# One graph-attention and FFN kernel: TensorE's heads written out in line, and one more pair of tiles without a second mask

## The chip, the cores and the metric

The kernel runs on one core of a Trainium2 chip. Its time is the device time of one execution in microseconds (us); before the change the median of three runs is 955.82 us (954.5 to 958.43). One further execution was profiled, and all rows below come from that one.

## The reference, cut to what matters

A graph-attention layer over 2048 nodes with 16 heads of 32 columns, and a mixture FFN behind it, each added to its input:

```python
seq    = (layernorm(x) @ W_seq).reshape(2048, 16, 32)
scores = score1[:, :, None] + score2[:, None, :]          # 16 x 2048 x 2048
attn   = softmax(leaky_relu(scores, 0.2) + (1 - adj) * -65500)
hidden = einsum('hij,jhd->ihd', attn, seq)
x = x + elu(hidden @ W_out + b_out)
x = x + ffn(layernorm(x))                                 # entmax gates, two CP-factored layers, gelu
```

Only the part from `scores` to `hidden` is touched by the change.

## The kernel before, in words

Everything runs in one launch with an instruction program of its own for each engine; semaphores alone order the engines against each other. There are three stages: the projection of x and the making of the edge bytes (up to about 105 us of the span), attention (to about 576 us), and the output projection with the FFN (to the end).

Attention needs no exponential per edge. The leaky ReLU has two slopes, so exp of a score splits into a factor of the row and a factor of the column, and which of the two slopes holds is one sign per edge. So a head is two masked sums: for each of 16 tiles of 128 neighbours j, a mask "edge and sum below zero" and a mask "edge and sum above zero", as fp8 bytes, are the stationary operands of TensorE, and the weighted values of the tile (`vals`, 33 columns, each cut into three bf16 parts, so 99 columns a side) are the moving ones.

The work of one head goes round as follows.

- ScalarE (L671) writes `signs`, the sign bytes of one tile against 2048 nodes; 14 of the 16 tiles of a head are its own. VectorE makes those of tiles 3 and 11 (L940).
- VectorE takes the tiles in pairs, called groups here (8 groups of 2 tiles to a head, `cut_pair`). In six groups it makes both masks: edges and signs (L960), then edges xor that mask (L963). In the other two, the edge groups (before: groups 3 and 7, tiles 6, 7, 14, 15), it makes the first mask only (L957).
- TensorE (`group`) passes each group over 8 PSUM banks, 2 tiles by 2 blocks of nodes a bank, which makes 32 steps of two matmuls. In a group with both masks each step is two matmuls of 99 columns (L1385, L1386). In an edge group the first mask meets the values of both sides at once (198 columns, L1389), and the raw edge bytes meet the values of the upper side (99 columns, L1391). There the edge bytes are negative and the upper weights are turned in sign beforehand (L992, L993).
- When the last group of a head has passed a bank, VectorE empties that bank (L971, eight times), then makes the row's scale (L977 to L983), and GpSimd scales and adds (`combine`, L552, L555) and weighs the values of a later head (L524).

The order on VectorE is written out: groups 2 to 7 of a head with the split of the next head's values (L931, L933) after group 6, then groups 0 and 1 of the next head, then the emptying of the banks. The masks lie in a ring of 8 tiles, so VectorE may be four groups ahead of TensorE, and the signs in a ring of 8 tiles, so ScalarE may be eight tiles ahead of VectorE. GpSimd starts `combine` when the xor masks of the next head's first groups are done (`emptying_starts`, L563: a count of finished xor masks up to group 1).

TensorE's program holds two heads (the value buffers alternate) inside a hardware loop of eight passes (L1397). The programs of VectorE, ScalarE and GpSimd loop over two heads in the same way.

Of the kernel before, what the change touches and what calls it, by code (L numbers as in the profile page):

```python
# [32 lines left out]
def gat_ffn(nc, x, adj_t, w_seq, a1, a2, w_out, b_out, proj, c1, win1, wout1_t, c2, win2, wout2_t, out):  # L33
    N, D = x.shape
    DH = a1.shape[0]
    H = D // DH
# [19 lines left out]
    NG = T // GROUP  # L56
# [8 lines left out]
    N_ACT, N_DVE = len(act_tiles), len(SIGN_ON_DVE)  # L65


    EDGE_FIRST, EDGE_STEP = 3, 4
    edge_groups = list(range(EDGE_FIRST, NG, EDGE_STEP))
    edge_tiles = [j for j in range(T) if j // GROUP in edge_groups]  # L70
    pos_groups = [g for g in range(NG) if g not in edge_groups]
# [2 lines left out]
    def up_to(tiles, j):  # L74

        return sum(k <= j for k in tiles)
# [3 lines left out]
    with ExitStack() as ctx:  # L80
# [436 lines left out]
        def upper_half(words):  # L517

            return words.bitcast(BF16)[..., 1::2]
# [302 lines left out]
        def _(dve):  # L822
# [302 lines left out]
            def ent_norm(part):  # L1125

                e, _, col = views(part)
                dve.wait_ge(u_ready, (1, C)[part])
                u = u_sb[:, ENT_TILES[part][0]:ENT_TILES[part][-1] + 1, :]
                step(nc.vector.tensor_reduce(col["sum"], u, AX.X, ALU.add))  # L1130
                step(nc.vector.tensor_scalar(col["mean"], col["sum"], 1.0 / E, None, ALU.mult))
                step(nc.vector.tensor_tensor(e["z"], u, over_e(col["mean"]), ALU.subtract))
                step(nc.vector.tensor_tensor(e["sq"], e["z"], e["z"], ALU.mult))
                step(nc.vector.tensor_reduce(col["sum"], e["sq"], AX.X, ALU.add))
                nc.vector.tensor_scalar(col["var"], col["sum"], 1.0 / E, EPS, ALU.mult, ALU.add).then_inc(var_ready, 1)

            def ent_sort(part):

                e, _, col = views(part)
                dve.wait_ge(var_std_ready, part + 1)  # L1140
                step(nc.vector.reciprocal(col["rstd"], col["std"]))
                step(nc.vector.tensor_tensor(e["z"], e["z"], over_e(col["rstd"]), ALU.mult))
                step(nc.vector.tensor_scalar(e["z"], e["z"], 0.5, None, ALU.mult))
                step(nc.vector.tensor_reduce(col["max"], e["z"], AX.X, ALU.max))
                step(nc.vector.tensor_tensor(e["z"], e["z"], over_e(col["max"]), ALU.subtract))

                for t in range(len(ENT_TILES[part])):
                    i = nc.vector.max(e["sorted"][:, t, 0:8], e["z"][:, t, :])
                step(i)
                for t in range(len(ENT_TILES[part])):  # L1150
                    i = nc.vector.match_replace(e["rest"][:, t, :], e["sorted"][:, t, 0:8], e["z"][:, t, :], -1e30)
                step(i)
                for t in range(len(ENT_TILES[part])):
                    i = nc.vector.max(e["sorted"][:, t, 8:16], e["rest"][:, t, :])
                step(i)
# [16 lines left out]
            def ent_values(part):  # L1172

                e, _, col = views(part)
                dve.wait_ge(root_ready, part + 1)
                step(nc.vector.tensor_tensor(e["tau"], e["mean"], e["root"], ALU.subtract))
                step(nc.vector.tensor_tensor(e["sq"], e["tau"], e["sorted"], ALU.is_le))
                step(nc.vector.tensor_reduce(col["support"], e["sq"], AX.X, ALU.add))
                step(nc.vector.tensor_tensor(e["pick"], over_t(k_row[:], part), over_e(col["support"]), ALU.is_equal))
                step(nc.vector.tensor_tensor(e["pick"], e["pick"], e["tau"], ALU.mult))  # L1180
                step(nc.vector.tensor_reduce(col["tau"], e["pick"], AX.X, ALU.add))
                step(nc.vector.tensor_tensor(e["z"], e["z"], over_e(col["tau"]), ALU.subtract))
                step(nc.vector.tensor_scalar(e["z"], e["z"], 0.0, None, ALU.max))
                step(nc.vector.tensor_tensor(e["a"], e["z"], e["z"], ALU.mult))
                a = a_all[:, ENT_TILES[part][0]:ENT_TILES[part][-1] + 1, :]
                step(nc.vector.tensor_copy(a[:, :, 0:E], e["a"]))
                step(nc.vector.tensor_copy(a[:, :, 2 * E:3 * E], e["a"]))
                nc.vector.tensor_tensor(a[:, :, E:2 * E], e["a"], a[:, :, 0:E].bitcast(F32), ALU.subtract).then_inc(a_ready, 1)
# [121 lines left out]
        def _(pe):  # L1310
# [51 lines left out]
            def side(i, j, s):  # L1362
                return upper_half(vals[i][:, j, s].rearrange("p a d -> p (a d)"))

            def group(h, i, g):
                js = range(g * GROUP, (g + 1) * GROUP)
                if g == 0:
                    pe.wait_ge(vals_ready, h + 1)
                pe.wait_ge(neg_cut, SIGNS + T * h + js[-1] + 1)
                if g in pos_groups:  # L1370
                    pe.wait_ge(pos_cut, N_POS * h + up_to(pos_groups, g))
                for b in range(BANKS):
                    if g == 0:
                        pe.wait_ge(bank_free, BANKS * h + b + 1)
                    if g == 0 or b == 0:
                        pe.sem_inc(pe_passed_waits)
                    for j in js:
                        for q in range(Q_PER_BANK):
                            n = slice((b * Q_PER_BANK + q) * P, (b * Q_PER_BANK + q + 1) * P)
                            first, last = j == 0 and q == 0, j == T - 1  # L1380
                            below, above = (psum[b][:, (q * 2 + s) * SIDE:(q * 2 + s + 1) * SIDE] for s in range(2))
                            both = psum[b][:, q * 2 * SIDE:(q + 1) * 2 * SIDE]
                            neg = masks[:, j % RING, 0, n].bitcast(F8)
                            if g in pos_groups:
                                mm(below, neg, side(i, j, 0), start=first, stop=last, skip_group_check=True)  # L1385
                                m = mm(above, masks[:, j % RING, 1, n].bitcast(F8), side(i, j, 1), start=False,  # L1386
                                       stop=last, skip_group_check=True)
                            else:
                                mm(both, neg, upper_half(vals[i][:, j].rearrange("p s a d -> p (s a d)")),  # L1389
                                   start=first, stop=last, skip_group_check=True)  # L1390
                                m = mm(above, edges[:, j, n].bitcast(F8), side(i, j, 1), start=False,  # L1391
                                       stop=last, skip_group_check=True)
                    m.then_inc(bank_passed, 1)

            pe.sem_inc(bank_passed, GROUPS_FREE * BANKS)
            pe.wait_ge(seq_ready, 2 + T)
            with pe.Fori(0, H // 2) as hp:  # L1397
                for i in range(2):
                    for g in range(NG):
                        group(2 * hp + i, i, g)  # L1400


            def turn_h(t, i, saved):
# [212 lines left out]
```

## Time and profile before

| | before |
|---|---|
| median of three runs | 955.82 us |
| the profiled execution's own time | 950.49 us |
| its span, first to last instruction | 947.8 us |
| TensorE matmul, weight load busy | 854.2, 769.8 us |
| VectorE, ScalarE, GpSimd busy | 702.5, 594.0, 127.9 us |
| mean granted TensorE clock | 0.948 of full speed |

The span is 2.7 us shorter than the profiled execution's own time, which is in turn 5.3 us below the median. Matmuls are pipelined, so the profile's duration of one (0.21 us) is longer than the distance from one start to the next; the distance between starts is what TensorE spends. A granted clock of 1.0 is 2.4 GHz, 0.5 is 1.2 GHz; a stretch between shows both levels in it.

### The profile page before, as it was taken

The page shows a single profiled execution, that of the slowest core. Times are in us where ns is not written, and L with a number is a line of the kernel's source. Part 1 is how long each engine was busy: PE and PEld are TensorE (multiplying, and loading weights), DVE is VectorE, ACT ScalarE, POOL GpSimd, SP SyncE. Part 2 cuts the span into 40 slices and gives each one's busy share as a digit, 9 for nine tenths or more (in the row PEclk, how much of TensorE's full clock was granted, in tenths as well). Part 3 has the DMA queues.
Part 4 walks back from the last instruction along what each step waited for, and adds up shares of the span by engine and source line. Part 5 has one row for each costly group of instructions (what it writes and reads, how often), then busy time and mean ns, then how long its engine had stood idle before and what let it go on. Part 6 is the DMA issues. An engine that isn't in the chain of part 4 may idle for free.

```text
span 947.8 us, 24882 instructions
## 1 busy us (share of the span) xinstructions
PE 854.2 (90%) x10064; PEld 769.8 (81%) x10064; DVE 702.5 (74%) x1021; ACT 594.0 (63%) x464; POOL 127.9 (13%) x91
## 2 busy tenths in 40 slices
PE   2899499898999989899898997899788999999996
PEld 2788399898999989899898985677566778787875
DVE  5543789999999999999999994766754755554633
ACT  1466899999899898998989951555342322212120
POOL 4000100122210222202222060320131000000000
PEclk9899699999999999999999997999788999999998
DMA  8376211001111011110111105331110001000001
GB/s 311 133 253 239 91 47 47 24 27 47 47 47 47 3 48 46 47 48 2 48 47 48 47 4 183 111 134 55 56 45 0 1 1 45 1 33 11 22 23 44
DMA packets 20104, 59.54 MB, mean 63 GB/s; under 512 B 2945, under 2 KB 5601, under 8 KB 16162
## 3 DMA queue, kind: packets, MB, share of 16 engines
q1 hardware_dynamic: 20002, 57.98, 17.0%
q8 instruction: 89, 1.46, 0.6%
q14 instruction: 13, 0.11, 0.0%
HBM read 49.45 MB, written 4.33 MB: 57 GB/s over the span
## 4 chain that ended last, share of the span: by engine, by line
PE 72%; DVE 12%; issue 7%; ACT 6%; DMA 1%; DVEq 0%; ACTq 0%; SPq 0%
PE bank L1386 13%; PE bank L1385 13%; PE bank L1555 9%; PE bank L1542 9%; PE bank L1389 6%; ACT signs L671 4%; PE bank L1416 4%; PE bank L1328 3%; DVE sums L971 3%; PE bank L1391 3%; PE bank L1450 3%; PE bank L1524 2%; DVE masks L960 2%; PE bank L1333 1%; PE bank L1460 1%
## 5 line engine op out<-in xcount | busy, mean ns | idle before, releaser
L671 ACT ACTIVATE signs<-s_bc,s 128x2048 int8<-128x2048 f32 x224 | 425.8, 1988 | 31.7 <-DVE masks L960 28.9
L1385 PE MATMUL bank<-vals,masks 128*128 128x99 bf16 x3072 | 307.7, 211 | 36.3 <-issue 19.9
L1385 PEld LDWEIGHTS bank<-vals,masks 128*128 128x128 fp8e4 x3072 | 299.7, 101 | 38.6 <-issue 38.2
L1386 PE MATMUL bank<-vals,masks 128*128 128x99 bf16 x3072 | 307.8, 213 | 0.0
L1386 PEld LDWEIGHTS bank<-vals,masks 128*128 128x128 fp8e4 x3072 | 298.8, 98 | 0.0
L1389 PE MATMUL bank<-vals,masks 128*128 128x198 bf16 x1024 | 142.8, 250 | 0.0
L1391 PE MATMUL bank<-vals,edges 128*128 128x99 bf16 x1024 | 141.5, 208 | 0.0
L960 DVE TENSOR_TENSOR masks<-edges,signs 128x1024 int32<-128x1024 int32 x96 | 120.3, 1253 | 9.1 <-ACT signs L671 8.1
L801 ACT ACTIVATE h_full<-bank 128x512 f32<-128x512 f32 x64 | 38.3, 598 | 140.4 <-PE bank L1542 135.1
L963 DVE TENSOR_TENSOR masks<-edges,masks 128x1024 int32<-128x1024 int32 x96 | 121.2, 1263 | 3.3
L1389 PEld LDWEIGHTS bank<-vals,masks 128*128 128x128 fp8e4 x1024 | 98.9, 97 | 0.0
L1391 PEld LDWEIGHTS bank<-vals,edges 128*128 128x128 fp8e4 x1024 | 98.3, 96 | 0.0
L1542 PE MATMUL bank<-z_parts,wout_hi 128*128 128x512 f32 (+1 forms) x256 | 89.9, 397 | 2.1 <-DVE z_parts L1235 2.1
L1262 DVE CAST hr_hi<-h_full 128x512 fp32r<-128x512 f32 x64 | 27.2, 425 | 67.9 <-ACT h_full L801 67.9
L552 POOL TENSOR_TENSOR sums<-sums,scale_n 128x1024 f32<-128x1024 f32 x15 | 29.6, 1976 | 329.1 <-DVE masks L963 326.4
L971 DVE TENSOR_REDUCE sums<-bank 128x132 f32<-128x396 f32 x128 | 65.9, 564 | 6.0 <-PE bank L1391 6.0
L1542 PEld LDWEIGHTS bank<-z_parts,wout_hi 128*128 128x128 f32 x256 | 48.2, 188 | 15.4 <-issue 6.0
L1555 PE MATMUL bank<-hr_hi,win_hi 128*128 128x512 f32 x128 | 50.4, 394 | 3.2 <-DVE hr_lo L1264 3.2
L1555 PE MATMUL bank<-hr_lo,win_hi 128*128 128x512 f32 x128 | 50.3, 393 | 0.0
L1555 PE MATMUL bank<-hr_hi,win_lo 128*128 128x512 f32 x128 | 50.3, 393 | 0.0
L1542 PE MATMUL bank<-z_parts,wout_lo 128*128 128x512 f32 (+1 forms) x128 | 49.8, 389 | 0.0
L940 DVE TENSOR_SCALAR signs<-s_bc,neg_s 128x2048 int8<-128x2048 f32 x32 | 41.0, 1281 | 8.7 <-PE bank L1386 7.5
(191 smaller groups left out, 1262.8 us busy)
## 6 DMA issues: line engine op xcount, KB each, us to landing
adj_stage<-in_adj_dram SPq DMA_DIRECT2D x16, 1024.0 KB, 4.8
s_bc<-s_rows SPq DMA_DIRECT2D x14, 1024.0 KB, 5.1
rows<-in_x_dram SPq DMA_DIRECT2D x4, 1024.0 KB, 11.9
x<-in_x_dram SPq DMA_DIRECT2D x4, 1024.0 KB, 6.8
hq<-rows SPq DMA_DIRECT2D x16, 256.0 KB, 2.7
out_dram<-out_rows SPq DMA_DIRECT2D x16, 256.0 KB, 2.0
stage<-in_L_ffn_Win_dram SPq DMA_DIRECT2D x5, 512.0 KB, 3.4
stage<-in_L_ffn_Wout_dram SPq DMA_DIRECT2D x5, 512.0 KB, 3.4
```

The lines of the kernel that those rows point to most:

```text
L671: nc.scalar.activation(signs[:, j % SIGNS, :], s1_bc[i][:], ACT.Sign, bias=s12[:, j, bass.ds(H + h, 1)]).then_inc(signs_act, 1)
L801: nc.scalar.activation(h_full[o % 2][:], psum[1 + o % 3][:, :], ACT.Gelu).then_inc(h_full_ready, 1)
L940: nc.vector.tensor_scalar(signs[:, j % SIGNS, :], s1_bc[i][:], neg_s2[:, j, bass.ds(h, 1)], EDGE, ALU.is_lt, ALU.mult).then_inc(signs_dve, 1)
L960: nc.vector.tensor_tensor(below, edge, sign, ALU.bitwise_and).then_inc(neg_cut, GROUP)
L963: nc.vector.tensor_tensor(masks[:, ring, 1, :].bitcast(I32), edges[:, pair, :].bitcast(I32), masks[:, ring, 0, :].bitcast(I32), ALU.bitwis ...
L971: nc.vector.tensor_reduce(sums[i][:, b * Q_PER_BANK:(b + 1) * Q_PER_BANK].rearrange("p q s d -> p (q s) d"), psum[b][:, 0:2 * Q_PER_BANK * ...
L1385: mm(below, neg, side(i, j, 0), start=first, stop=last, skip_group_check=True)
L1386: m = mm(above, masks[:, j % RING, 1, n].bitcast(F8), side(i, j, 1), start=False, stop=last, skip_group_check=True)
L1389: mm(both, neg, upper_half(vals[i][:, j].rearrange("p s a d -> p (s a d)")), start=first, stop=last, skip_group_check=True)
L1391: m = mm(above, edges[:, j, n].bitcast(F8), side(i, j, 1), start=False, stop=last, skip_group_check=True)
L1542: m = mm(psum[1 + o % 3][:, :], left[l][:, k, o * P:(o + 1) * P], z1[s][:, k, :], start=(k == 0 and l == s), stop=(k == KR - 1 and s == 1))
L1555: m = mm(psum[4 + r][:, :], left[l][:, o, r * P:(r + 1) * P], right[s][:], start=(o == 0 and l == s), stop=(o == KO - 1 and s == 1))
```

## The change

TensorE's loop over eight passes of two heads becomes 16 heads one behind the other in its program, with constants where the loop had registers. And the edge groups go from groups 3 and 7 to groups 1, 4 and 7, so tiles 2, 3, 8, 9, 14 and 15 have no second mask.

```diff
-    EDGE_FIRST, EDGE_STEP = 3, 4
+    EDGE_FIRST, EDGE_STEP = 1, 3
     edge_groups = list(range(EDGE_FIRST, NG, EDGE_STEP))
     edge_tiles = [j for j in range(T) if j // GROUP in edge_groups]
     pos_groups = [g for g in range(NG) if g not in edge_groups]
...
             pe.sem_inc(bank_passed, GROUPS_FREE * BANKS)
             pe.wait_ge(seq_ready, 2 + T)
-            with pe.Fori(0, H // 2) as hp:
-                for i in range(2):
-                    for g in range(NG):
-                        group(2 * hp + i, i, g)
+            for h in range(H):
+                for g in range(NG):
+                    group(h, h % 2, g)
```

What hangs on `edge_groups` moves with it: the scale of the edge bytes (L642), the weights turned in sign (L992, now three groups), the choice in `cut_pair` and in `group`, and the counts of xor masks. The count that `emptying_starts` waits for goes up to group 1, and group 1 is now an edge group, so GpSimd is released by the xor mask of group 0.

## Rows read from the trace of the kernel before

**Rows 1.** The page, the chain that ended last: shares of the span.
```profile
PE 72%; DVE 12%; issue 7%; ACT 6%; DMA 1%; DVEq 0%; ACTq 0%; SPq 0%
PE bank L1386 13%; PE bank L1385 13%; PE bank L1555 9%; PE bank L1542 9%; PE bank L1389 6%; ACT signs L671 4%; PE bank L1416 4%; PE bank L1328 3%; DVE sums L971 3%; PE bank L1391 3%; PE bank L1450 3%; PE bank L1524 2%; DVE masks L960 2%; PE bank L1333 1%; PE bank L1460 1%
```

**Rows 2.** Waits: engine, line <- releaser: us in total, times, longest.
```profile
ACT signs L671 <- DVE masks L960: 28.9, 13, 3.6
PE bank L1385 <- issue: 19.9, 7, 3.0
DVE masks L960 <- ACT signs L671: 8.1, 11, 2.1
```

**Rows 3.** Windows: length, busy (instructions) by engine, granted clock, DMA share, GB/s.
```profile
core 0: us, PE busy (x) PEld busy (x) DVE busy (x) ACT busy (x) POOL busy (x), PEclk, DMA share, GB/s
228.13:286.36 58.23, 55.37 (x1025) 55.21 (x1026) 55.06 (x61) 53.23 (x29) 10.21 (x9) 0.97 0.12 39
283.34:286.34 3.00, 0.14 (x4) 0.03 (x2) 2.87 (x5) 3.00 (x3) 2.97 (x3) 0.90 0.00 0
286.36:289.78 3.42, 3.42 (x48) 3.42 (x49) 2.83 (x6) 1.99 (x2) 0.17 (x1) 0.59 0.02 5
289.78:340.00 50.22, 50.22 (x959) 50.22 (x957) 47.85 (x49) 46.74 (x26) 5.70 (x5) 1.00 0.12 44
```

**Rows 4.** Timeline of TensorE at two starts of a head, without and with the jump.
```profile
256.30 0.21 PE L1385 MATMUL bank<-vals,masks 128*128 128x99 bf16 x1
259.36 0.21 PE L1385 MATMUL bank<-vals,masks 128*128 128x99 bf16 x1
...
283.27 0.21 PE L1391 MATMUL bank<-vals,edges 128*128 128x99 bf16 x1
286.34 0.24 PE L1385 MATMUL bank<-vals,masks 128*128 128x99 bf16 x1 [2.86 <-issue]
...
290.57 0.21 PE L1385 MATMUL bank<-vals,masks 128*128 128x99 bf16 x1
```

**Rows 5.** Timeline of TensorE: first matmuls of groups 3, 4, 5 and 7.
```profile
265.49 0.25 PE L1389 MATMUL bank<-vals,masks 128*128 128x198 bf16 x1
269.86 0.21 PE L1385 MATMUL bank<-vals,masks 128*128 128x99 bf16 x1
272.89 0.21 PE L1385 MATMUL bank<-vals,masks 128*128 128x99 bf16 x1
278.97 0.25 PE L1389 MATMUL bank<-vals,masks 128*128 128x198 bf16 x1
```

**Rows 6.** Timeline of VectorE over one head, cut to what is used.
```profile
259.53 1.23 DVE L960 TENSOR_TENSOR masks<-edges,signs 128x1024 int32<-128x1024 int32 x1
260.79 1.23 DVE L963 TENSOR_TENSOR masks<-edges,masks 128x1024 int32<-128x1024 int32 x1
261.93 1.22 DVE L957 SCALAR_TENSOR_TENSOR masks<-edges,signs 128x1024 int32<-128x1024 int32 x1
263.07 1.28 DVE L940 TENSOR_SCALAR signs<-s_bc,neg_s 128x2048 int8<-128x2048 f32 x1
...
281.03 3.90 DVE L971 TENSOR_REDUCE sums<-bank 128x132 f32<-128x396 f32 x8
285.06 1.34 DVE L977 TENSOR_TENSOR den<-sums,row_scale 128x32 f32<-128x32 f32 x1
...
287.58 1.23 DVE L960 TENSOR_TENSOR masks<-edges,signs 128x1024 int32<-128x1024 int32 x1 [0.45 <-ACT signs L671]
```

**Rows 7.** Timeline of ScalarE over one head.
```profile
260.89 26.62 ACT L671 ACTIVATE signs<-s_bc,s 128x2048 int8<-128x2048 f32 x14 [3.56 <-DVE masks L960]
```

**Rows 8.** Timeline of GpSimd: one steady head, then the last head.
```profile
281.27 1.92 POOL L552 TENSOR_TENSOR sums<-sums,scale_n 128x1024 f32<-128x1024 f32 x1 [22.41 <-DVE masks L963]
...
548.43 2.84 POOL L552 TENSOR_TENSOR sums<-sums,scale_n 128x1024 f32<-128x1024 f32 x1 [2.72 <-DVE scale_n L983]
```

**Rows 9.** Timeline of VectorE beside it in the last head.
```profile
548.27 1.23 DVE L960 TENSOR_TENSOR masks<-edges,signs 128x1024 int32<-128x1024 int32 x1
549.53 2.82 DVE L963 TENSOR_TENSOR masks<-edges,masks 128x1024 int32<-128x1024 int32 x1
```

**Rows 10.** Windows: second head's first group, and the whole last head.
```profile
138.77:142.46 3.69, 3.69 (x68) 3.28 (x66) 3.52 (x9) 3.69 (x3) 2.12 (x2) 1.00 0.00 0
...
546.62:576.41 29.79, 27.49 (x515) 27.00 (x512) 26.01 (x24) 11.16 (x8) 13.77 (x6) 1.00 0.22 73
```

**Rows 11.** DMA queues, 286.4 to 341.5 us: packets, MB, share.
```profile
q8 instruction: 10, 0.16, 1.2%
```

## The prediction

> **What bounds the kernel now.** I read the chain of waits first: 72% of the span is TensorE, and the largest lines are those of attention; behind TensorE, VectorE and "issue" are left [rows 1]. "Issue" is time in which the engine waited for nothing that the profile shows, so the table of waits comes next: TensorE sits idle before L1385 for 19.9 us in seven pieces with no releaser, while ScalarE's longest wait there is for VectorE (28.9 us) and VectorE waits for ScalarE only 8.1 us [rows 2]. L1385 is the first matmul of a head, and seven is the number of jumps back in a loop of eight passes. Then the windows, to see what surrounds one such piece. One pass of two heads takes 58.23 us, of which TensorE is busy 55.37; in the 3 us ahead of the next pass it does nothing, the 3.42 us after that run at a mean granted clock of 0.59, that is mostly at 1.2 GHz, and from there on TensorE is busy 50.22 of 50.22 us at 2.4 GHz [rows 3]. So in attention TensorE is the bound wherever it is not held by the jump. The other two engines are close behind: VectorE needs 28.05 us from group 2 of one head to group 2 of the next, with 0.45 us of waiting at its end [rows 6], and ScalarE 26.62 us for 14 tiles [rows 7].
>
> **The loop written out.** From the last matmul of a pass to the first of the next there are 3.07 us [rows 4]; an ordinary distance is 0.05, so 3.02 are lost, where the profile says 2.86 idle. The seven together are 19.9 us idle [rows 2]; with the same 0.16 us each for the tail of the pipeline that makes 21.0 us. After the jump group 0 takes 286.34 to 290.57, 4.23 us; without a jump it takes 256.30 to 259.36, 3.06 us [rows 4]. The 1.17 us between them are the half clock of that stretch [rows 3]: seven times, 8.2 us. A head boundary inside the loop body (the one at 256.30) has neither. Straight code has no jump, so I take the whole 29.2 us as gone. What is late next is the question of the covers below. What the jump might still cost elsewhere is nothing: the exit of the loop goes, too, but there TensorE waits for the hidden rows anyway.
>
> **The third edge group.** Its price is on TensorE. A group with both masks takes 269.86 to 272.89, 3.03 us; an edge group 265.49 to 269.86, 4.37 us, and the last one of a head 278.97 to 283.27 and one more step of 0.05, 4.35 or a little less [rows 4, 5]. The difference is 1.28 to 1.34; I take 1.32, for 16 heads 21.1 us, all of it on the path as long as TensorE is the bound. A head is then (58.23 - 3.02 - 1.17) / 2 = 27.0 us without jump, and 28.3 with the third edge group.
>
> On VectorE it takes away one of two instructions: a pair with both masks takes 259.53 to 261.93, 2.40 us, one with a single mask 261.93 to 263.07, 1.14 us [rows 6]. So VectorE's head shrinks from 28.05 to 26.8 us. That is worth nothing by itself while TensorE takes 28.3, but it is the cover of the first part: with the jumps alone taken out, TensorE would need 27.0 and VectorE 27.6 to 28.05 us a head, and VectorE would have been the bound. The new head leaves 1.5 us of room on VectorE and 1.7 us on ScalarE (26.62 against 28.3). If the room on VectorE were gone, every microsecond a head would cost some 15 us.
>
> The tightest date is the start of a head. VectorE empties the banks behind TensorE and comes to group 2 only at 259.53, when TensorE has been in the head since 256.30; both masks are ready at 261.93 to 262.0, 5.7 us into the head [rows 4, 6]. TensorE comes to group 2 after groups 0 and 1, so at 6.1 us now, and at 3.06 + 4.37 = 7.4 us with group 1 an edge group. The date becomes easier.
>
> **GpSimd's release moves by a group.** Now L552 starts at 281.27, just behind the xor of group 1, beside L971, which runs its eight pieces in 3.90 us undisturbed [rows 6, 8]. After the change the xor of group 0 releases it, and VectorE's next instruction is L957 on group 1, with two operands in SBUF. What the two do to each other stands in the last head: L552 issued 0.16 us into an L960 takes 2.84 us instead of 1.92, L960 keeps its 1.23, and the L963 behind it takes 2.82 instead of 1.23 [rows 8, 9]. So the one that came first runs and the other stands. VectorE issues the next mask about 0.08 us before the end of the one ahead, while L552 came 0.16 us after that end; so L957 is first, L552 waits about 1 us and lands beside L971, where it is today. Cost: nothing as I take it; if it went the other way, 1.9 us of VectorE per head, and a little below nothing is excluded, as GpSimd is waited for by no one here.
>
> The Trainium skill ("SBUF — State Buffer", "Who interferes with whom") has this as a rule that speaks against the change: a VectorE instruction with two SBUF inputs and a GpSimd instruction that reads SBUF exclude each other for the whole instruction, whoever issues first. The trace agrees (2.84 against 1.92 us for L552). By the rule the result hangs on 0.2 us of order alone; with VectorE first the sum is as below, with GpSimd first it is the first rival's.
>
> **The ends of the stage.** The first group of head 1 takes 3.69 us instead of 3.06 [rows 10], because VectorE comes late to the banks; with 1.26 us less on VectorE and 1.3 us more on TensorE in head 0 that goes: -0.6 us (0 to -0.8). The last head takes 29.79 us with TensorE busy 27.49 [rows 10]: GpSimd's scaling and weight pieces hold up VectorE's masks there. The same work meets the same masks; group 3, then with two masks, meets it longer, group 4 with one shorter, and TensorE comes to both later. I take -0.6 us, between -2.3 (all idle time gone) and +1.0. One more group turned in sign at L993 is a fraction of a microsecond once.
>
> **Sum.** -29.2 + 21.1 - 0.6 - 0.6 = -9.3 us. For the profiled execution 950.49 - 9.3 = 941.2; its own time is 5.3 us below the median of the runs, so the median becomes 955.82 - 9.3 = 946.5 us. With the bounds (jumps 28.5 to 29.6, edge groups 20.5 to 21.4, ends) the sum lies between -11.9 and -6.3, 944 to 949.5.
>
> **Rivals.** First, VectorE becomes the bound because GpSimd gets in ahead of L957 in each head: 28.05 - 1.26 + 1.91 = 28.7 us against 28.3, 0.4 us a head more for 14 heads, 5.6 us: 952. For it: the issue times are 0.2 us apart. Against: L977 (1.34 us, against its small operands) already stands behind a GpSimd instruction and would stand less, and VectorE has 1.5 us of room before.
>
> Second, on the slower side: the gap is not the jump's but the instruction stream's, and returns in straight code every two heads. The code of a pass is fetched anew each time, ten packets with 0.16 MB in 55 us [rows 11], so the straight program needs as many, and each can come late. Price: 29.2 us stay while 21.1 are added, 946.5 + 29.2 = 975.7. It decides from the third gap of 4.2 us on, as 9.3 / 4.2 = 2.2. Against it: ten packets come in a pass in which TensorE has no gap at all [rows 3, 11], and the boundary at 256.30, as many instructions on, has none.
>
> Third, the last head and head 1 lose all their waits: 943.5 to 944.5, the good end of the sum.
>
> **How the numbers follow.** Forecast (944 to 949.5) 0.75; VectorE the bound 0.10 (950 to 954); gaps stay, one to all 0.06 (951 to 976); the good end and below 0.05; 0.04 for small troubles between 949.5 and 951. A measurement of this kernel tells about 0.5% from no change, so below 951.0 is faster and above 960.6 slower: faster 0.75 + 0.05 + 0.04 + a third of the first rival, 0.87; same 0.08; slower 0.05. The range that leaves out no more than 2 in 10 is 942.5 to 951.
>
> **What would show it.** Right: no idle time with the name "issue" before L1385; a granted clock of 1.0 from the first 6 us of attention to its end; 28.3 us from head to head; ScalarE and VectorE each waiting about 1.5 us a head for the engine behind; L957 still 1.2 us; attention from 109.4 to about 567. Wrong: TensorE waiting for masks at each head's group 1 or 2 (first rival), or a gap with a clock of 0.5 behind it every second head (second).

## The result, and the profile after

The changed kernel takes 942.35 us (942.1 to 943.1, four runs) beside 956.06 us for the kernel before: ratio 0.9856, interval 0.9834 to 0.9877, 13.7 us faster. A second set on another occasion gave 943.88 us beside 955.84 (0.9871, 0.9848 to 0.9895). Over all executions made here the median is 943.4 us after (10) and 955.3 us before (65), 11.9 us between them. The forecast was 946.5, with 944 to 949.5 as its main range and 942.5 to 951 as the wider one: the direction and the places were right, the gain was put at 9.3 us and was 12 to 14, and the first median lies 0.15 us under even the wider range.

The profiled execution of the changed kernel took 942.28 us, its span is 940.6 us. Its page, the chain that ended last, and three lines of its waits, which answer to [rows 1, 2]:

```profile
PE 84%; DVE 9%; DMA 2%; ACT 2%; issue 2%; SPq 1%; DVEq 0%; ACTq 0%
```

```profile
ACT signs L671 <- DVE masks L960: 16.8, 12, 2.1
DVE sums L971 <- PE bank L1391: 16.7, 15, 4.4
...
PE bank L1385 <- DVE masks L963: 14.6, 1, 14.6
```

TensorE's share of the chain rose from 72 to 84%, "issue" fell from 7 to 2%. The line "L1385 <- issue" is gone; the one wait that L1385 has left is the start of the stage. VectorE and ScalarE now wait for the engine behind them: VectorE about 1.1 us a head, ScalarE 1.6 (its 14 tiles still take 26.62 of 28.24 us). The forecast gave them 1.5 and 1.7. Windows of the changed kernel, one head and a bit, all of attention, and what lies behind (columns as in [rows 3]):

```profile
228.00:256.50 28.50, 28.50 (x519) 28.50 (x518) 27.05 (x30) 27.18 (x15) 6.04 (x4) 1.00 0.11 39
...
110.30:565.90 455.60, 453.42 (x8192) 453.17 (x8192) 422.34 (x454) 421.36 (x224) 97.86 (x62) 1.00 0.12 42
565.90:940.60 374.70, 340.62 (x1474) 267.74 (x1472) 207.10 (x441) 113.24 (x178) 27.96 (x18) 0.92 0.13 43
```

The same two windows of the profile that the prediction was made from:

```profile
109.44:576.40 466.96, 444.75 (x8192) 442.56 (x8192) 436.74 (x470) 421.44 (x224) 85.22 (x62) 0.97 0.11 41
576.40:947.80 371.40, 336.80 (x1472) 264.97 (x1472) 208.78 (x441) 113.21 (x178) 28.07 (x18) 0.93 0.13 43
```

Attention is 11.4 us shorter, TensorE idle for 2.2 of 455.6 us there, its clock at 2.4 GHz but for the start (granted 0.64 from 110.3 to 114.8 us, 1.00 from there on). The stages behind it, which the change doesn't touch, are 3.3 us longer in this pair of executions, and the start of attention is 0.9 us later. TensorE's timeline at the boundary that was a jump's in [rows 4], and two heads on:

```profile
281.08 0.21 PE L1391 MATMUL bank<-vals,edges 128*128 128x99 bf16 x1
281.13 0.21 PE L1385 MATMUL bank<-vals,masks 128*128 128x99 bf16 x1
...
337.60 0.21 PE L1385 MATMUL bank<-vals,masks 128*128 128x99 bf16 x1
```

Head follows head at the ordinary 0.05 us, and two heads take 56.47 us, 28.24 each (28.3 forecast). What VectorE does there, and GpSimd beside it, against [rows 6, 8]:

```profile
275.19 1.22 DVE L957 SCALAR_TENSOR_TENSOR masks<-edges,signs 128x1024 int32<-128x1024 int32 x1
277.52 4.37 DVE L971 TENSOR_REDUCE sums<-bank 128x132 f32<-128x396 f32 x8 [1.12 <-PE bank L1391]
282.03 1.52 DVE L977 TENSOR_TENSOR den<-sums,row_scale 128x32 f32<-128x32 f32 x1
```

```profile
275.43 2.75 POOL L552 TENSOR_TENSOR sums<-sums,scale_n 128x1024 f32<-128x1024 f32 x1 [20.02 <-DVE masks L963]
```

L957 was first by 0.24 us and keeps its 1.22; L552 stands behind it and takes 2.75 instead of 1.92. VectorE then waits 1.12 us for TensorE's first bank (0.65 in the next head). L977 takes 1.52 us here; the prediction expected it to stand less than its 1.34.

### The profile page after: what moved, and what is told of

Read it like the earlier page. It is cut to its first block, busy times and chain, and to the rows that moved or that the text cites. A ratio compares the mean times of both kernels' runs of the same rounds, so it can differ in the third digit from the quotient of the medians.

```text
span 940.6 us, 24484 instructions
## 1 busy us (share of the span) xinstructions
PE 867.6 (92%) x10064; PEld 783.8 (83%) x10064; DVE 685.8 (73%) x1005; ACT 594.0 (63%) x464; POOL 140.9 (15%) x91
## 3 DMA queue, kind: packets, MB, share of 16 engines
q1 hardware_dynamic: 20002, 57.98, 17.6%
HBM read 49.45 MB, written 4.33 MB: 57 GB/s over the span
## 4 chain that ended last, share of the span: by engine, by line
PE 84%; DVE 9%; DMA 2%; ACT 2%; issue 2%; SPq 1%; DVEq 0%; ACTq 0%
PE bank L1389 14%; PE bank L1386 13%; PE bank L1385 12%; PE bank L1541 9%; PE bank L1554 9%; PE bank L1391 7%; PE bank L1415 4%; PE bank L1328 3%; PE bank L1449 3%; PE bank L1523 2%; PE bank L1459 1%; PE bank L1333 1%; DVE sums L971 1%; PE bank L1472 1%; PE bank L1423 1%
## 5 line engine op out<-in xcount | busy, mean ns | idle before, releaser
L1385 PE MATMUL bank<-vals,masks 128*128 128x99 bf16 x2560 | 250.6, 208 | 14.6 <-DVE masks L963 14.6
L1385 PEld LDWEIGHTS bank<-vals,masks 128*128 128x128 fp8e4 x2560 | 244.4, 99 | 14.8 <-issue 14.8
L1386 PE MATMUL bank<-vals,masks 128*128 128x99 bf16 x2560 | 250.7, 210 | 0.0
L1386 PEld LDWEIGHTS bank<-vals,masks 128*128 128x128 fp8e4 x2560 | 244.3, 96 | 0.0
L1389 PE MATMUL bank<-vals,masks 128*128 128x198 bf16 x1536 | 213.6, 250 | 2.1 <-DVE masks L957 2.1
L1391 PE MATMUL bank<-vals,edges 128*128 128x99 bf16 x1536 | 211.5, 207 | 0.0
L1389 PEld LDWEIGHTS bank<-vals,masks 128*128 128x128 fp8e4 x1536 | 148.4, 97 | 2.3 <-issue 2.3
L1391 PEld LDWEIGHTS bank<-vals,edges 128*128 128x128 fp8e4 x1536 | 147.4, 96 | 0.0
L960 DVE TENSOR_TENSOR masks<-edges,signs 128x1024 int32<-128x1024 int32 x80 | 99.6, 1245 | 12.2 <-ACT signs L671 7.2
L963 DVE TENSOR_TENSOR masks<-edges,masks 128x1024 int32<-128x1024 int32 x80 | 99.6, 1245 | 2.7
L552 POOL TENSOR_TENSOR sums<-sums,scale_n 128x1024 f32<-128x1024 f32 x15 | 41.9, 2794 | 286.8 <-DVE masks L963 283.1
L971 DVE TENSOR_REDUCE sums<-bank 128x132 f32<-128x396 f32 x128 | 69.2, 570 | 16.7 <-PE bank L1391 16.7
L957 DVE SCALAR_TENSOR_TENSOR masks<-edges,signs 128x1024 int32<-128x1024 int32 x48 | 60.6, 1264 | 0.1
```

Of the source, the lines that this page charges most:

```text
L552: nc.gpsimd.tensor_tensor(pair, pair, scale_n[i][:].unsqueeze(3).to_broadcast([P, T, 2, DH]), ALU.mult)\
L957: nc.vector.scalar_tensor_tensor(out=below, in0=edge, scalar=NO_SIGN, in1=sign, op0=ALU.bitwise_and, op1=ALU.bitwise_and).then_inc(neg_cut ...
L960: nc.vector.tensor_tensor(below, edge, sign, ALU.bitwise_and).then_inc(neg_cut, GROUP)
L963: nc.vector.tensor_tensor(masks[:, ring, 1, :].bitcast(I32), edges[:, pair, :].bitcast(I32), masks[:, ring, 0, :].bitcast(I32), ALU.bitwis ...
L971: nc.vector.tensor_reduce(sums[i][:, b * Q_PER_BANK:(b + 1) * Q_PER_BANK].rearrange("p q s d -> p (q s) d"), psum[b][:, 0:2 * Q_PER_BANK * ...
```

## The experiments

**The kernel before, more executions of it.** Three more profiles and a row of timed runs, with no edit, because the profiled execution was 5.3 us under the median.

> The kernel before, unchanged, to see more executions of it. The sum of the prediction was made against one profiled execution of 950.5 us, whose seven jumps cost 29.3 us (21.0 idle, 8.3 at half clock); the timed executions took 954.5 to 958.4. Theory A: in the timed executions the jumps cost more, 33 to 36 us, because the gaps are longer or the half clock lasts longer behind each; then their granted clock is below 0.948 and a profile of a longer execution shows attention at 470 us or more. Rival B: attention takes 467 us in every execution, and the 4 to 8 us lie in the stages before and behind it, which the change doesn't touch. Rival C: the profiled execution was one of a kind, and this profile is 955 too with everything stretched alike.

> The kernel before, another profile, for the price of a jump. Theory: the seven gaps again sum to 21.0 us (+-0.3), but the half clock behind them to anything from 8 to 12 us; attention 467 to 472 us. Rival: the gaps themselves vary from execution to execution by more than 1 us in sum.

> As the look before: gaps 21.0 us in sum, half clock behind them 8 to 12 us, attention 467 to 472 us.

Measured: 955.34 us (12 runs, 953.37 to 957.6), and 955.44 and 955.59 for the two further profiled executions; as the comparison kernel it ran from 946.54 to 961.18. Attention and what is behind it in the three profiles (spans 953.8, 953.7, 953.8):

```profile
109.20:579.80 470.60, 448.68 (x8192) 446.69 (x8192) 437.31 (x470) 421.52 (x224) 85.16 (x62) 0.96 0.11 41
579.80:953.80 374.00, 340.43 (x1473) 267.60 (x1472) 207.20 (x441) 113.15 (x178) 27.98 (x18) 0.92 0.12 43
```

```profile
109.30:578.20 468.90, 446.40 (x8192) 444.33 (x8192) 437.13 (x470) 421.47 (x224) 85.18 (x62) 0.96 0.11 41
578.20:953.70 375.50, 340.51 (x1472) 267.69 (x1472) 206.82 (x441) 113.14 (x178) 27.95 (x18) 0.92 0.12 43
```

```profile
109.70:579.00 469.30, 446.03 (x8192) 443.80 (x8192) 437.27 (x470) 421.43 (x224) 85.18 (x62) 0.97 0.12 41
```

Attention takes 468.9 to 470.6 us there, 467.0 in the execution that the prediction read; the stages behind take 374.0 to 375.5, there 371.4. So that execution was a short one in both parts. No single account holds: the 6 us between the spans lie about half in attention (theory A) and half behind it (rival B), but attention is not 467 us in every execution. Rival C is out, too: the stage before attention did not stretch (it ends at 109.2 to 109.7 us, 109.4 in the execution read), and 5 of the 65 executions of this kernel made here were under 951 us, so a short one is nothing singular. Inside attention the seven gaps are nearly the same (19.9 to 20.5 us idle by the waits; 21.0 to 21.6 by the starts, the last a little over the 21.3 expected); what differs most is the half clock behind them (8.3 us in the execution read, then 10.6, 9.7 and 8.9). In the first of these profiles:

```profile
344.53 0.24 PE L1385 MATMUL bank<-vals,masks 128*128 128x99 bf16 x1 [3.14 <-issue]
```

```profile
344.53:349.82 5.29, 5.29 (x64) 5.29 (x65) 4.03 (x5) 3.85 (x3) 0.00 (x0) 0.50 0.03 6
286.00:290.40 4.40, 4.40 (x66) 4.40 (x67) 3.81 (x7) 2.96 (x2) 0.37 (x2) 0.65 0.01 4
```

Behind one jump the whole first group ran at 1.2 GHz and took 5.29 us, behind another 4.4 us, where 3.06 is the price without. With the starts of the groups read as in [rows 4], the jumps cost 29.3 us in the prediction's execution and 31.6, 30.9 and 30.6 us in these, not the 33 to 36 of theory A. Most of the rest of the difference inside attention is the last head, 30.8 us in two of the three profiles against 29.8.

**One part alone: the heads in line, edge groups 3 and 7.** The edit is against the changed kernel.

```diff
-    EDGE_FIRST, EDGE_STEP = 1, 3
+    EDGE_FIRST, EDGE_STEP = 3, 4
```

> Only the 16 heads in line; edge groups stay 3 and 7. TensorE needs 27.0 us a head, VectorE 27.6 to 28.05 by the rows of before. Theory: VectorE becomes the bound, 27.7 us a head, TensorE waits about 0.7 us in each, attention 29.3 + 14 x 27.7 + 29.6 = 447 us, 9 less than with the change: 934 us (931 to 938). Rival 1: VectorE's extra was the jump's doing and TensorE stays the bound with 27.0 us a head: 437 us, 924. Rival 2: TensorE's waits at the head's start bring back the half clock: 28.5 us a head and more, 945.

> Only the heads in line, once more, beside the kernel with the add on VectorE. Theory: 936 +- 1 with 27.8 us a head, VectorE without idle time; 7 us under the full change (942.4 and 943.9 so far). Rival: the 936.0 was one chip's; 940 or more.

Measured: 936.04 us (ratio to before 0.9828, 0.9787 to 0.9869) and, again, 936.81 (0.9801, 0.9777 to 0.9825); both expectations right, their rivals out. This is 7 us under the full change. Its waits, a window of two heads, and VectorE and GpSimd in it, four views of the first of the two runs:

```profile
PE bank L1385 <- issue: 12.3, 15, 2.2
```

```profile
277.40:333.10 55.70, 54.30 (x1029) 54.05 (x1027) 54.23 (x62) 53.28 (x29) 10.21 (x9) 1.00 0.10 40
```

```profile
279.48 1.34 DVE L977 TENSOR_TENSOR den<-sums,row_scale 128x32 f32<-128x32 f32 x1
```

```profile
278.83 1.93 POOL L524 TENSOR_TENSOR vals<-seq,weight 128x1024 f32 x1
```

Two heads take 55.7 us, 27.8 each, and TensorE waits 0.6 to 1.1 us in each of the steady heads, before group 2, whose masks VectorE makes after emptying the banks. The profile calls these waits "issue", the same name as the jumps: 15 of them, about one a head, at another place. The clock stays at 1.00, so waits of this length did not bring the half clock back (rival 2). VectorE is busy 54.23 of the 55.7 us; the only wait that its timeline names is 0.45 us for ScalarE in every second head. L977 stands from 279.48 to the end of L524 at 280.76, some 1.1 us more than the 0.21 it takes in the last head, where no L524 runs beside it.

**The other part alone: the third edge group, loop kept.** The edit is against the kernel before.

```diff
-    EDGE_FIRST, EDGE_STEP = 3, 4
+    EDGE_FIRST, EDGE_STEP = 1, 3
```

> Only the edge groups 1, 4 and 7; TensorE keeps its loop. Attention 455.6 us as after the change, and seven jumps more. Theory A (jumps cost 33 to 36 us in ordinary executions): 942.4 + 34 = 976 us, with a spread of some us between executions. Rival B (29.3 us in each execution): 971.7, spread below 1 us. Rival D: the room that the third edge group gives VectorE and ScalarE hides part of the jump: below 968.

Measured: 973.49 us (970.01 to 977.55), 1.0209 of before (1.0166 to 1.0252): 19.7 us slower than the kernel before and 30 slower than the full change.

```profile
PE bank L1385 <- issue: 19.6, 7, 3.1
```

```profile
354.57:357.71 3.14, 3.14 (x64) 3.09 (x65) 2.63 (x4) 1.14 (x1) 0.00 (x0) 1.00 0.03 5
```

The seven gaps are there as before. The window is the first group behind one of them: granted clock 1.00, 3.14 us, so behind this gap there was next to no half clock; behind the six others the first group took 4.33 to 4.51. By the starts of the groups a jump costs 3.1 to 4.7 us here and the seven 29.3 us, which is rival B's price, and the median lies between theory A and rival B. But the spread of 7.5 us is not rival B's, and in this profile the jumps don't explain it: the execution is the longest of the six (977.55 us), and what makes it long is the last head (1.5 us longer than after the change) and the stages behind attention (378.1 us, 3.4 longer). The room on the other engines hides none of the jumps (rival D).

**GpSimd's release put back behind group 1's mask.**

```diff
-                pool.wait_ge(pos_cut, N_POS * (h + 1) + up_to(pos_groups, GROUPS_AHEAD - 1))
+                pool.wait_ge(neg_cut, SIGNS + T * (h + 1) + GROUP * GROUPS_AHEAD)
```

> The changed kernel, but GpSimd is released for its scaling when group 1 of the next head has its mask, as before the change, not by the xor of group 0. Theory: L552 goes back from 2.8 to 1.9 us, L957 keeps 1.2 us, TensorE's heads stay 28.24 us: 942.4 +- 0.5. Rival: the meeting of GpSimd and VectorE costs TensorE something at the heads' starts: 1 us or more faster.

Measured: 943.12 us (8 runs), 0.2 above the expected band, attention 455.55 us against 455.60. The mean of L552 went from 2.79 back to 1.98 us, and TensorE's heads did not move by 0.01 us. Groups of instructions in it, with busy us, mean ns and the idle time before them:

```profile
L957 DVE SCALAR_TENSOR_TENSOR masks<-edges,signs 128x1024 int32<-128x1024 int32 x48 | 60.6, 1263 | 0.1
L552 POOL TENSOR_TENSOR sums<-sums,scale_n 128x1024 f32<-128x1024 f32 x15 | 29.6, 1975 | 302.3 <-DVE masks L957 298.9 <-DVE scale_n L983 3.5
```

L957 is 1263 ns here and 1264 in the changed kernel: the earlier release costs nothing, and the prediction's first rival is out.

**A loop again, with four heads to a pass.**

```diff
-            for h in range(H):
-                for g in range(NG):
-                    group(h, h % 2, g)
+            with pe.Fori(0, H // 4) as hp:
+                for i in range(4):
+                    for g in range(NG):
+                        group(4 * hp + i, i % 2, g)
```

> The changed kernel with TensorE's loop put back, but four heads to a pass, so three jumps instead of seven or none. Theory (each jump costs its 3.0 us of idle time and 0 to 2.2 us of half clock behind it, nothing else): attention 455.6 + 3 x (4.0 to 5.2) = 468 to 471 us, 942.5 + 14 = 956 us (954 to 958). Rival (a longer body of 256 KB of code meets gaps inside it, too): more than three gaps without a releaser before L1385, above 960.

Measured: 959.69 us (12 runs, 956.91 to 964.52), 1.7 us above the expected band.

```profile
PE bank L1385 <- issue: 11.9, 3, 4.1
```

```profile
228.89:233.40 4.51, 4.51 (x64) 4.51 (x65) 4.20 (x4) 3.76 (x2) 0.00 (x0) 0.62 0.03 7
347.35:352.70 5.35, 5.35 (x65) 5.35 (x66) 4.40 (x4) 4.40 (x3) 0.00 (x0) 0.50 0.03 6
```

Three gaps and no more, so the rival is out: straight code of four heads runs without one. But the gaps are 4.0 us idle on the mean (11.9 / 3) instead of 2.84 (19.9 / 7), and the half clock behind them 1.5 to 2.3 us: 18.3 us for three jumps by the starts of the groups, where 12 to 15.6 were expected. Part of the longer gap can be seen in the instruction queue. These are its lines in two windows, around a gap of the kernel before (283.2 to 286.4 us) and around one of this kernel (224.5 to 228.9 us): packets, MB, share of 16 engines.

```profile
q8 instruction: 1, 0.02, 2.2%
```

```profile
q8 instruction: 1, 0.02, 2.9%
```

The packet takes 1.1 us in the one (2.2% of 16 x 3.2) and 2.0 in the other (2.9% of 16 x 4.4). In all 35 gaps of the five profiles with two heads to a pass such a packet starts between 0.15 us before the gap and 0.5 us into it, and TensorE goes on 1.9 to 2.1 us after the packet's end; in the three gaps here the packet takes 1.6 to 2.0 us and TensorE goes on 1.9 to 2.3 us after it. So the length of a gap follows that packet; what the packet holds is not in the trace. Why the packet takes longer here (another one was begun 0.3 to 1.4 us ahead of it each time), and what fills the 1.9 us and more behind it, stays open.

**The change again.**

> The changed kernel once more, beside many more executions of the kernel before on the same chip. Theory: 942 to 943 with attention 455.6 us to 0.2 us as in the first profile and in the one with the later release; against the median of before over all executions (954) 11.5 us faster. Rival: attention varies from execution to execution here, too, by 2 us or more.

Measured: 943.88 us (6 runs, 942.81 to 946.88), 0.9871 of before: 12.0 us faster, and 0.9 us above the 942 to 943 expected.

```profile
110.40:565.95 455.55, 453.38 (x8192) 453.09 (x8192) 422.18 (x454) 421.29 (x224) 97.87 (x62) 1.00 0.12 42
565.95:942.70 376.75, 342.76 (x1473) 269.46 (x1472) 207.01 (x441) 113.23 (x178) 27.97 (x18) 0.91 0.13 43
```

Attention is 455.5 to 455.6 us in both profiles of this kernel and in the one with the later release, so the rival is out; the executions differ behind it (374.6 to 376.8 us).

**A version beyond both.** The kernel with only the heads in line, and GpSimd's add moved to VectorE (heads 0 and 1 of VectorE's program stand ahead of its loop for that):

```diff
-                pool.wait_ge(scaled_ready, h + 1)
-                nc.gpsimd.tensor_tensor(hidden[:, :, bass.ds(DH * h, DH)], ..., ALU.add).then_inc(head_done, 1)
...
+                if not (isinstance(h, int) and h == 0):
+                    dve.wait_ge(scaled_ready, h)
+                    nc.vector.tensor_tensor(hidden[:, :, bass.ds(DH * (h - 1), DH)], sums[1 - i][:, :, 0, 0:DH],
+                                            sums[1 - i][:, :, 1, 0:DH], ALU.add).then_inc(head_done, 1)
```

> Heads in line, edge groups 3 and 7, and GpSimd's second step of combine (L555, 1.09 us) done by VectorE behind L983, so that GpSimd's weighing (L524) starts about 1.2 us earlier and can end beside the emptying of the banks. Theory (with the heads alone in line VectorE is the bound at 27.8 us a head, of which 1.1 us is L977 standing behind L524): L977 falls to 0.2 us, the add costs 0.7, heads go to 27.4 us, median 930 (927 to 933). Rival: L524 can't start before TensorE has ended the head, so as VectorE gets faster L977 stands behind it again; then the 0.7 us are only added: 28.3 us a head, 943.

Measured: 928.53 us (926.88 to 929.93), 0.9718 of before (0.9693 to 0.9743), the best kernel here; the expected 927 to 933 holds, the rival's 943 is out. L977 is line 974 in it and the add is line 984:

```profile
277.09 0.38 DVE L974 TENSOR_TENSOR den<-sums,row_scale 128x32 f32<-128x32 f32 x1
...
278.14 0.69 DVE L984 TENSOR_TENSOR rows<-sums 128x512 f32 x1
```

```profile
275.49 1.93 POOL L524 TENSOR_TENSOR vals<-seq,weight 128x1024 f32 x1 [0.28 <-PE bank L1394]
```

L524 now ends at 277.42, L974 takes 0.38, and a head takes 27.2 us, within 0.3 of TensorE's own 27.0. VectorE does more work and finishes sooner: about 0.95 us less at L977, which now ends almost with its 0.2 us of work, outweigh the 0.69 of the add, and the 0.45 us wait for ScalarE in every second head is gone as well.

## Why the prediction was right in its steps and short in its size

**The loop.** Right as a mechanism: the gaps and the half clock behind them went entirely, and came back with the loop, once per jump. Mis-sized: 29.2 us forecast, 29.3 in the execution read, 30.6 to 31.6 in three others of this kernel. The prediction had one price for the half clock (1.17 us a jump) and carried it seven times; behind single jumps it was measured from 0.1 to 2.2 us. The second rival, gaps of the instruction stream in straight code, is out. The prediction took it that the straight program needs as many instruction packets as the loop. The instruction queue of attention, first before, then after, shows 13 fewer with seven jumps fewer:

```profile
q8 instruction: 78, 1.28, 1.1%
```

```profile
q8 instruction: 65, 1.06, 0.9%
```

The loop of four heads has 74. That code is fetched around a jump and not run would fit this, but is not shown: the loop's program also has register instructions that the straight one lacks. The Trainium skill ("Runtime: NRT & Kernel Launch", "Instruction fetch mechanics") says that a taken branch whose target is not in the current window of two pages breaks the sequential prefetch and stalls until the target's page is fetched. The gaps agree with it, as each ends 1.9 to 2.3 us after an instruction packet.

**The third edge group.** 21.1 us were forecast for 16 heads. Heads 1 to 14 took 1.26 us each, not 1.32 (17.6 instead of 18.5): the added one, group 1, takes 4.32 us, and the one that moved from group 3 to 4 takes 4.35 instead of the 4.37 of [rows 5]. In head 0 it cost 0.2 us instead of 1.3, as the half clock of the start ended earlier there (first group 4.4 against 5.3 us). Whether that is luck stays open: the five profiles with the third edge group show 4.2 to 4.7 us there, five of the seven others 5.3 and two of them 4.2 and 4.6. Together heads 0 to 14 were forecast 2.0 us too dear.

**The ends.** Head 1 lost its wait (0.8, forecast 0.6). The last head, 29.8 us in the execution read, is 30.7 us now: +0.95, forecast +0.7. Against the 30.8 us of two other profiles it would have been nothing.

**The sum and what failed.** In the pair of executions -29.3 + 17.6 + 0.2 - 0.8 + 0.95 = -11.35 us in attention, as the windows have it (-11.4), against -9.3. Two steps failed, both in size. The first is the term of the third edge group: for heads 0 to 14 it put 19.8 us (of its 21.1), which measured 17.8, half of the difference lying in head 0. With that alone put right the forecast would have been 944.5, still 0.6 to 2.1 us above the two medians. The second is the last step: "its own time is 5.3 us below the median of the runs, so the median becomes 955.82 - 9.3". That took the 5.3 us for an offset that the changed kernel would have as well, and the price of the jumps for the same in every execution. They are no offset: the execution read was a short one, by 2 to 4 us in attention (jumps and last head) and by 3 to 4 behind it. The first part the change removes, since attention of the changed kernel takes 455.5 to 455.6 us each time. Against the three other profiles attention fell by 13.3 to 15.1 us, while the stages behind it stayed within 374.0 to 376.8. The range, built from bounds of one execution's rows, held neither: jumps at 28.5 to 29.6 us and edge groups at 20.5 to 21.4.

**The covers.** ScalarE's room, the easier date at group 2 and the release of GpSimd, which cost nothing, came out as worked out; VectorE's room is 1.1 us instead of 1.5. One argument against the first rival was wrong: L977 was to stand less behind GpSimd and stands more, 1.52 us in each head where it was 1.34 and 1.52 by turns. What the prediction had in its hands and did not carry through: with the jumps alone gone it put VectorE at 27.6 to 28.05 us a head, and the changed head at 28.3. The third edge group was thus bought for more than it relieves. Measured: heads in line -19 us, third edge group +7 on top.

## What to carry to other kernels

Where an engine is the bound and its loop's pass shows a fixed hole at the jump, count the hole and the half clock behind it, and look at several executions for the second. Before an engine's work is shifted to relieve another, compare the two heads that result, not the instruction that goes. And an idle time named "issue" can be a wait for another engine: place and count tell which it is.

## What the runs showed that was not expected

The clock behind a gap of about 3 us varied: one gap of 3.03 us was followed by next to no half clock, others by up to a whole group at 1.2 GHz; what decides it is not shown. A jump back over four heads of code idles TensorE 4.0 us, over two heads 2.84, and each of these gaps ends some 2 us after an instruction packet does. An operation of 0.2 us on VectorE (L977) took 1.2 to 1.5 us in the steady heads of every kernel here but the last, ending when GpSimd's weighing (L524) ended, and 0.3 to 0.4 us in the last.
